# The causal mask added by two bf16 products in PSUM in place of a fused add and maximum on VectorE

### Which function is being tuned?

```python
# attention, on q = layernorm(x), k = v = ctx
scores = einsum('bqh,bkh->bqk', q @ Wq.T, k @ Wk.T) / sqrt(256)
scores = where(causal, scores, -inf)
probs = softmax(scores, axis=1)
x = x + tanh(g_xattn) * einsum('bqk,bkh->bqh', probs, v @ Wv.T)
# feed-forward, on xn = layernorm(x); fq = fake quantisation to 8 bits
xq = fq(xn)                       # one scale for the whole tensor
h = fq(silu(xq @ wg.T) * (xq @ wu.T))
x = x + tanh(g_ffn) * (h @ wd.T)
```

### Which lines change?

The fused VectorE operation added the mask, negated the sum, wrote it to SBUF and took its minimum. It is replaced by a plain maximum of the PSUM bank, with the result negated. The mask is now a 128x128 bf16 tile, which TensorE adds onto the diagonal blocks in PSUM through a product with the bf16 identity, once per tile of keys. The exponential reads the PSUM bank and no longer the SBUF copy, with its scale back at 1. The copy is gone, and so is VectorE's wait for the constants.

```diff
-        causal = sb("causal", [P, S])
+        causal = sb("causal", [P, P], BF16)
...
-        neg_scores = [sb(f"neg_scores{p}", [P, S + P]) for p in range(2)]
...
                     for f in range(KT):
-                        last = nc.tensor.matmul(bank(SC)[:, c0:c0 + n], ctxT(b)[:, f, k * P:(k + 1) * P],
-                                                uT[b % 2][:, f, k * P:S], start=(f == 0), stop=(f == KT - 1))
+                        nc.tensor.matmul(bank(SC)[:, c0:c0 + n], ctxT(b)[:, f, k * P:(k + 1) * P],
+                                         uT[b % 2][:, f, k * P:S], start=(f == 0), stop=False)
+                    last = nc.tensor.matmul(bank(SC)[:, c0:c0 + P], ident_bf[:], causal[:], start=False, stop=True)
                 last.then_inc(scores_done, 1)
...
-                nc.scalar.activation(probs0[p][:], neg_scores[p][:, 0:S], ACT.Exp, bias=neg_max[:, b, 0:1], scale=-1.0,
+                nc.scalar.activation(probs0[p][:], bank(SC)[:, 0:S], ACT.Exp, bias=neg_max[:, b, 0:1],
                                      accum_out=row_sum[:, b, 0:1])
-                nc.scalar.activation(probs1[p][:], neg_scores[p][:, S:S + P], ACT.Exp, bias=neg_max[:, b, 1:2],
-                                     scale=-1.0, accum_out=row_sum[:, b, 1:2]).then_inc(exp_done, 1)
+                nc.scalar.activation(probs1[p][:], bank(SC)[:, S:S + P], ACT.Exp, bias=neg_max[:, b, 1:2],
+                                     accum_out=row_sum[:, b, 1:2]).then_inc(exp_done, 1)
...
                 dve.wait_ge(scores_done, b + 1)
-                for k, (c0, n) in enumerate(((0, S), (S, P))):
-                    last = nc.vector.tensor_tensor_reduce(neg_scores[b % 2][:, c0:c0 + n], bank(SC)[:, c0:c0 + n],
-                                                          causal[:, 0:n], -1.0, -MASKED, ALU.add, ALU.min,
-                                                          accum_out=neg_max[:, b, k:k + 1])
-                last.then_inc(max_done, 1)
+                nc.vector.tensor_reduce(neg_max[:, b, 0:1], bank(SC)[:, 0:S], AX.X, ALU.max, negate=True)
+                nc.vector.tensor_reduce(neg_max[:, b, 1:2], bank(SC)[:, S:S + P], AX.X, ALU.max,
+                                        negate=True).then_inc(max_done, 1)
...
-            dve.wait_ge(consts, 3)
```

More of the change, by code:

```diff
@@ L323, in _ @@
                                     pattern=[[-1, P]], channel_multiplier=1).then_inc(consts, 1)
-            nc.gpsimd.affine_select(out=causal[:, 0:P], in_=causal[:, 0:P], compare_op=ALU.is_ge, fill=MASKED, base=0,
+            nc.gpsimd.affine_select(out=causal[:], in_=causal[:], compare_op=ALU.is_ge, fill=MASKED, base=0,
                                     pattern=[[1, P]], channel_multiplier=-1).then_inc(consts, 1)
```

### What did one profiled run look like?

The page is one execution under the profiler, slowest core; times in us unless marked ns, Lnnn a source line. Parts: engine busy times, 40 slices in busy tenths (PEclk is TensorE's granted clock), DMA queues, the critical chain, the costliest instruction groups (busy, mean ns, idle before and its releaser), DMA issues.

```text
span 120.9 us, 1859 instructions
## 1 busy us (share of the span) xinstructions
PE 107.8 (89%) x642; PEld 85.5 (71%) x644; DVE 90.9 (75%) x231; ACT 70.0 (58%) x127; POOL 51.2 (42%) x55
## 2 busy tenths in 40 slices
PE   6996999999989999999989697899999797878970
PEld 6884888888878988888879595544444386656750
DVE  0056388698998988667748697985999997888792
ACT  0401135453736578585685784988888820998700
POOL 7002222092661918456190212107766641577820
PEclk9999999999999999999999999999999999999999
DMA  2999999960000000000000000000000000023455
GB/s 93 350 330 422 417 416 408 413 274 7 0 0 0 0 8 0 0 0 0 0 0 5 3 0 0 0 0 0 5 0 0 0 0 0 0 76 127 152 173 173
DMA packets 5513, 11.65 MB, mean 96 GB/s; under 512 B 640, under 2 KB 2688, under 8 KB 5504
## 3 DMA queue, kind: packets, MB, share of 16 engines
q1 hardware_dynamic: 4784, 10.49, 22.9%
q10 hardware_dynamic: 720, 1.05, 2.5%
HBM read 9.44 MB, written 2.10 MB: 95 GB/s over the span
## 4 chain that ended last, share of the span: by engine, by line
PE 51%; DVE 25%; POOL 7%; DMA 7%; issue 6%; ACT 2%; ACTq 1%; DVEq 0%; POOLq 0%
PE ps L409 11%; PE ps L393 9%; PE ps L428 8%; DVE hmax L1033 8%; DMA xs<-in_x 7%; PE ps L626 4%; POOL hq L380 3%; DVE shared L1028 3%; PE ps L438 3%; PE ps L419 3%; PE ps L440 3%; PE ps L439 2%; PE ps L449 2%; PE ps L584 2%; POOL shared L367 2%
## 5 line engine op out<-in xcount | busy, mean ns | idle before, releaser
L584 PE MATMUL ps<-xq,wguT 128*128 128x512 bf16 x78 | 17.2, 379 | 0.5 <-DVE xq L1002 0.4
L367 POOL TENSOR_TENSOR shared<-up_sb,silu 128x1024 f32<-128x1024 f32 x5 | 11.8, 2363 | 10.5 <-ACT up_sb L765 10.5
L393 PE MATMUL ps<-wvT,shared 128*128 128x256 f32 x64 | 16.1, 397 | 0.0
L342 POOL TENSOR_SCALAR xn<-xs,mv,rstd 128x256 f32<-128x256 f32 x12 | 15.0, 1259 | 0.6
L409 PE MATMUL ps<-shared,a_sb 128*128 128x256 f32 x64 | 15.1, 380 | 0.0
L389 PE MATMUL ps<-ones 128*128 128x128 f32 x98 | 13.7, 302 | 1.0 <-POOL ones L317 1.0
L584 PEld LDWEIGHTS ps<-xq,wguT 128*128 128x128 bf16 x80 | 7.7, 98 | 9.6 <-issue 0.7
L337 POOL TENSOR_TENSOR rstd<-var,minus_half 128x2 f32<-128x2 f32 x7 | 4.9, 696 | 22.3 <-DVE var L856 22.3
L389 PEld LDWEIGHTS ps<-ones 128*128 128x128 f32 x98 | 13.0, 215 | 1.5 <-POOL ones L317 1.0
L393 PEld LDWEIGHTS ps<-wvT,shared 128*128 128x128 f32 x64 | 12.2, 201 | 1.8 <-DMA shared<-in_xc 0.2
L409 PEld LDWEIGHTS ps<-shared,a_sb 128*128 128x128 f32 x64 | 12.0, 190 | 1.5
(11 more groups left out here) (124 smaller groups left out, 195.7 us busy)
## 6 DMA issues: line engine op xcount, KB each, us to landing
shared<-in_xc SPq DMA_DIRECT2D x6, 512.0 KB, 15.0
out<-xs SPq DMA_DIRECT2D x7, 256.0 KB, 2.1
xs<-in_x SPq DMA_DIRECT2D x3, 512.0 KB, 12.2
shared<-in_wgu SPq DMA_DIRECT2D x3, 512.0 KB, 10.6
shared<-in_xc SPq DMA_DIRECT2D x3, 256.0 KB, 5.6
wd<-in_wd SPq DMA_DIRECT2D x1, 768.0 KB, 13.6
wvT<-in_wvT ACTq DMA_DIRECT2D x1, 256.0 KB, 3.8
wq_sb<-in_wq ACTq DMA_DIRECT2D x1, 256.0 KB, 4.8
```

The source lines that it names most:

```text
L342: last = nc.gpsimd.tensor_scalar(xn2[b % 2][:, t, :], xs[:, QT * b + t, :], mv2[:, b, t, 0:1], rstd2[:, b, t:t + 1], ALU.subtract, ALU.mult)
L367: nc.gpsimd.tensor_tensor(hid[:, 2 * i + 1, :], up_sb[i % 2][:], silu1[i % 2][:], ALU.mult).then_inc(hid_done[1], 1)
L393: last = nc.tensor.matmul(bank2(VB[b % 3])[:, k, :], ctxT(b)[:, e, k * P:(k + 1) * P], wvT[:, e, :], start=(e == 0), stop=(e == KT - 1))
L584: last = nc.tensor.matmul(bank(4 * half + 2 * g + c), wguT[:, i, g, k, :], xq[:, k, col:col + CH], start=(k == 0), stop=(k == KT - 1))
```

### What were the times without the change?

| what | value |
|---|---|
| time, median of 3 runs | 122.48 us (122.24 to 122.75) |
| the profiled execution's own time | 122.75 us |
| its span in the trace | 120.9 us |
| granted TensorE clock | 1.0 throughout |
| TensorE busy | 107.8 us, 89% |
| VectorE busy | 90.9 us, 75% |
| ScalarE busy | 70.0 us, 58% |
| GpSimd busy | 51.2 us, 42% |
| 22 to 67 us: TensorE, VectorE, ScalarE busy | 43.76, 36.89, 27.58 of 45 us |

### Did it help?

The kernel now needs 0.57% more time.

The changed kernel took 122.9 us (median of 9 runs, 122.58 to 123.74), the kernel before, run beside it, 122.25 us (122.12 to 122.75). The ratio is 1.0057 with a 95% interval of 1.0031 to 1.0084: slower by about 0.7 us, between 0.4 and 1.0. The ratio lies just above the 0.5% at which the prediction drew its line, in the outcome that it gave a chance of 0.23, with an interval that reaches to both sides of the line. The profiled execution took 123.01 us with a span of 121.2 us.

The account below looks back on a forecast made before the run. The prediction took TensorE to bound the kernel in the attention stage: +0.45 us for mask products in four paying periods, less 0.15 for the removals, makes +0.3 us, 122.8 us, with a range of 122.2 to 123.5 us.

Parts of the forecast that it names:

- the outcome that it gave a chance of 0.23: Whole kernel: slower by over 0.5%; within 0.5% had a chance of 0.69, faster by over 0.5% had 0.08.
- TensorE bounds the attention stage: Attention stage: the chain of waits is TensorE work almost end to end, 6.95 us from one batch's scores to the next.
- A bf16 product of 128 columns costs 0.056 us, 0.11 us per batch: Scores on TensorE: two added mask products of 56 ns each per batch, at most 0.8 us over seven batches.
- Three waiting periods absorb the longer scores: Ahead of the attention products of batches 1, 2 and 6, TensorE idled 0.37, 0.38, 0.49 us, so longer scores cost nothing.
- The four paying periods: The other four of the seven batch periods pay 0.11 us each for the mask products, 0.45 us together.
- the prediction's own sum: Whole kernel: +0.45 us for the mask products less 0.15 for the removals, giving +0.3 us.
- The removals give back some 0.15 us in the three waiting periods: Batches 1, 2, 6: maximum 0.05 us shorter, exponential some 0.04; together 0.1 to 0.3 us, entered as 0.15.
- The prediction's strongest other way: Shorter maximum and exponential save 0.2 us or more per waiting period, mask products hide in TensorE's queue: 122.0 us; no separate chance.
- The last batch's maximum hides behind GpSimd: Last batch: the row maximum hides behind GpSimd's 0.72 us.

### Why was the prediction right in direction and place, and less than half in size?

**The cause.** The slowdown is two short bf16 products per batch on TensorE, each costing 0.11 us, twice its own 0.056 us of columns, because the fp32 weight load behind it takes 0.11 us. With these products alone added to the kernel before, it took 123.03 us against 122.38, and its attention stage (from the scores of batch 0 to the residual of batch 6) grew by 0.80 us. With everything in the change but the products it took 122.06 us, and the stage shrank by 0.17 us. The whole change grew it by 0.65 us, and made the kernel 1.0057 times as long, about 0.7 us, where +0.3 was forecast. The forecast of 122.8 us lies near the measured 122.9 partly by luck, as it was added to 122.48 us for the kernel before and that kernel measured 122.25 beside the changed one.

**TensorE bounds the attention stage: right.** From the scores of batch 4 to those of batch 5 the chain is TensorE work without a gap, 6.95 us before and 7.16 after.

**A bf16 product of 128 columns costs 0.056 us, 0.11 us per batch: this is the step that failed.** It cost 0.11 us each, 0.21 to 0.22 us per batch. The price had been read from 16 bf16 products in a row, transposes of weights (0.89 us), where each is followed by a bf16 weight load. Between fp32 products the next weight load is fp32, and it takes about 0.11 us; the product's own 0.055 us hides only half of it. The trace of the changed kernel and two more kernels show this. In the last batch one of the same mask products stands ahead of bf16 products and costs 0.056 us: it and the eight behind it start within 0.50 us. Widening one of the two products from 128 to 256 columns, which then streams for 0.11 us, left the 7.16 us from the scores of batch 4 to those of batch 5 as they were. And four fp32 instructions per batch of 64 columns, about 0.054 us of streaming each, took 0.11 us each (7.40 us from scores to scores). The Trainium skill, "TensorE: Matmul & The Clock Gate", section "LDWEIGHTS (loading the stationary operand)", puts a weight load at its columns divided by 1.2 in ns. For 128 columns that gives an estimate of 107 ns, and the 0.11 us between fp32 loads here agrees. The same page of the Trainium skill, section "Weight-path perf modes — Fast Weight Load (FWL) and DoubleRow", has a faster load for full loads of 128 columns that aren't fp32. The 0.056 us spacing of the bf16 stream agrees with that, since loads of 0.107 us would not fit in it, and so do the records of single loads, 0.10 us in bf16 against 0.19 in fp32; that this mode was on is not shown otherwise.

**Three waiting periods absorb the longer scores: right.** They absorbed even 0.22 us, but with little to spare. Of these 0.22 us 0.16 lie ahead of VectorE's row maximum. In batches 2 and 6 of the kernel before the maximum began 0.23 us after the scores had ended (31.00 and 59.91 us), held up by the residual and the statistics of the previous batch; in the changed kernel 0.05 to 0.06 us are left. The prediction had read the same 0.23 us off batch 4, which has no such wait. With 0.45 us more per batch (the mask products in fp32) batch 2 took 0.18 us and batch 6 0.11 us more than before. From scores to scores, or to the residual in the last case, the seven periods changed like this:

| batch | before, us | after, us | change, us |
|---|---|---|---|
| 0 | 6.78 | 6.99 | +0.21 |
| 1 | 7.54 | 7.52 | -0.02 |
| 2 | 7.56 | 7.54 | -0.02 |
| 3 | 7.03 | 7.17 | +0.14 |
| 4 | 6.95 | 7.16 | +0.21 |
| 5 | 7.37 | 7.60 | +0.23 |
| 6, to the residual | 6.00 | 5.90 | -0.10 |

The sum is +0.65 us. The four paying periods were named rightly; batch 3 had 0.09 us of hidden wait of its own, which took off part of its price. With the price of a product put right, the prediction's own sum is 4 x 0.22 - 0.15 = +0.73 us, inside the measured 0.4 to 1.0; with the price as predicted it was +0.3. With the last batch, below, the two traces differ by 0.65 - 0.09 = 0.56 us.

**The removals give back some 0.15 us in the three waiting periods: right in sum, wrong in how.** In the attention stage they gave 0.14 us with the whole change in place, and 0.17 us without the products. But the plain maximum is no shorter than the custom operation: 0.42 and 0.28 us, and 0.54 us to the next operation where it was 0.55. The accumulator reads that fell away had overlapped. And the exponentials, 0.04 and 0.03 us shorter and 0.07 us together, pay only in batch 6 of the three. In batches 1 and 2 VectorE puts a 1.20 or 1.73 us maximum over weights between the row maximum and the reciprocal of the row sum, so ScalarE has long finished when the reciprocal is taken. The prediction had the wait of all three run through the exponential. In batch 1 of the kernel before (start us, us):

```profile
25.19 1.20 DVE L869 TENSOR_REDUCE wmax<-shared 128x4 f32<-128x1024 f32 x1
25.44 0.19 ACT L651 ACTIVATION_READ_ACCUMULATOR probs<-neg_scores,neg_max 128x1 f32 x1
26.30 0.16 DVE L836 RECIPROCAL inv_sum<-row_sum 128x2 f32<-128x2 f32 x1
```

ScalarE is done at 25.63 us, and the reciprocal comes at 26.30. The prediction's strongest other way, 0.2 us or more saved in every waiting period, would need far more than the removals gave with the products left out: 0.03, 0.03 and 0.09 us.

**The last batch's maximum hides behind GpSimd: right for the maximum, but not all of that batch is hidden.** The wait ahead of the last attention products fell from 0.15 to 0.06 us with the whole change and to 0.07 without the mask products, and stayed at 0.16 with the products alone. That is 0.09 us which the prediction had not counted: the maximum hides, but the reciprocal behind the exponentials comes 0.09 us sooner after the residual (3.62 us before, 3.53 after), and they are 0.08 us shorter there.

### What carries over to other kernels?

Price a matmul by its neighbours. In these traces it costs the longer of its own columns and of the weight load behind it, and where that load is fp32 (0.11 us for 128 columns here) a bf16 product of 128 columns costs as much as one of 256. Ahead of bf16 work the same product cost 0.056 us. A product put on an engine that has no idle time must be paid for by an operation that leaves the chain; swapping a fused VectorE operation for a plain one of the same shape freed only 0.01 us. Put a price on absorbing too: here the slack ahead of the row maximum was 0.23 us, and the longer scores used up 0.16 of it. Before crediting a shorter operation, see which operation ends the wait behind it: of three waiting periods, one gained 0.09 us from the removals and two 0.03.

### What did the runs show of the hardware that was not expected?

- The fp32 work behind a 128-column bf16 product is held up by 0.05 to 0.06 us, behind a 256-column one not at all, and bf16 work behind a 128-column one not at all either. Going from bf16 back to fp32 has no price of its own in these traces.
- The fused custom operation with two inputs and an SBUF output (0.42 and 0.29 us, accumulator reads of 0.08 us overlapped) is as fast on VectorE as a plain reduction of the same PSUM columns (0.42 and 0.28 us).
- An fp32 product is two instructions with two weight loads, so an fp32 product of 64 columns cost 0.22 us (0.45 us for two), twice what a bf16 product of 128 or 256 columns cost at the same place.
- One GpSimd clip in the down projection waited 0.43 to 0.45 us in five of the six traces and 0.10 us in that of the kernel with the products alone. What sets it stays open.
